# Attention with a gate: projection work of a step in three large parts instead of six smaller ones, and three score-maximum blocks placed between the scores

**Profile.** One profiled execution on the slowest core, in us unless ns is written; L12 is line 12 of the kernel. 1 busy time (PEld: TensorE's weight loads), 2 busy tenths in 40 slices (PEclk: granted clock), 3 DMA queues, 4 the chain that ended last, 5 costly groups with the idle time before them and its releaser, 6 DMA issues.

```text
span 680.9 us, 17693 instructions
## 1 busy us (share of the span) xinstructions
PE 633.0 (93%) x7401; PEld 317.8 (47%) x7401; DVE 521.6 (77%) x884; ACT 439.9 (65%) x589; POOL 219.4 (32%) x180
## 2 busy tenths in 40 slices
PE   2389999999999999999999999999999999999996
PEld 1247533446444454545455454545454544443333
DVE  6986377676888888788788878887887887775657
ACT  3574111118787867787777778687868776767660
POOL 3657301101621232034114112420241135426985
PEclk9879999999999999999999999999999999999999
DMA  8941431230112110221112111202141122023543
GB/s 321 288 120 49 101 102 48 96 110 33 53 55 66 48 64 9 76 62 57 45 45 70 36 65 33 94 10 75 45 136 65 52 71 92 11 76 122 189 144 132
DMA packets 48507, 57.29 MB, mean 84 GB/s; under 512 B 19492, under 2 KB 25900, under 8 KB 48172
## 3 DMA queue, kind: packets, MB, share of 16 engines
q1 hardware_dynamic: 46124, 51.97, 23.8%
q10 hardware_dynamic: 2304, 4.20, 1.7%
HBM read 28.95 MB, written 9.10 MB: 56 GB/s over the span
## 4 chain that ended last, share of the span: by engine, by line
PE 80%; DVE 11%; POOL 2%; issue 2%; ACT 2%; DMA 2%; SPq 0%; ACTq 0%; DVEq 0%
PE accp L881 19%; PE fillp L782 13%; PE fillp L820 11%; PE stp L857 10%; DVE tops L1436 7%; PE stp L939 7%; PE fillp L797 6%; PE fillp L989 4%; PE stp L865 3%; PE fillp L831 2%; POOL qks L1641 1%; PE stp L948 1%; PE stp L738 1%; PE stp L720 1%; DVE stats L1335 1%
## 5 line engine op out<-in xcount | busy, mean ns | idle before, releaser
L1436 DVE TENSOR_REDUCE tops<-fillp 128x4 f32<-128x512 f32 x576 | 371.4, 686 | 108.3 <-PE fillp L820 75.7
L1235 ACT ACTIVATE probs<-stp,exp_scale 128x1024 f32<-128x1024 f32 (+3 forms) x384 | 331.0, 896 | 72.1 <-PE stp L865 58.7
L881 PE MATMUL accp<-probs,va 128*32 128x512 f32 (+3 forms) x1536 | 163.6, 498 | 0.7 <-DVE raw L1472 0.7
L857 PE MATMUL stp<-qks 53*128 53x512 f16 (+3 forms) x768 | 128.3, 329 | 0.2
L820 PE MATMUL fillp<-qks 51*128 51x512 f16 (+3 forms) x832 | 119.4, 313 | 8.4 <-DVE tops L1436 8.4
L782 PE MATMUL fillp<-xs,wqks 128*128 128x256 f16 (+1 forms) x696 | 97.0, 290 | 5.3 <-POOL wqks L1649 5.3
L857 PEld LDWEIGHTS stp<-qks 53*128 53x128 f16 x768 | 37.7, 93 | 96.2 <-issue 57.5
L1629 POOL CAST pieces<-qk 128x512 f16<-128x512 f32 x32 | 19.5, 611 | 194.8 <-ACT qk L1131 194.8
L782 PEld LDWEIGHTS fillp<-xs,wqks 128*128 128x128 f16 x696 | 64.3, 99 | 30.9 <-issue 13.7
L820 PEld LDWEIGHTS fillp<-qks 51*128 51x128 f16 x832 | 42.2, 93 | 73.3 <-DVE tops L1436 64.8
L865 PE MATMUL stp<-maskb,identb 64*128 64x64 bf16 (+1 forms) x1024 | 64.0, 202 | 0.0
(11 more groups left out here) (178 smaller groups left out, 560.1 us busy)
## 6 DMA issues: line engine op xcount, KB each, us to landing
qks<-pieces SPq DMA_DIRECT2D x192, 64.0 KB
g_d<-probs ACTq DMA_DIRECT2D x16, 256.0 KB, 2.0
att<-raw SPq DMA_DIRECT2D x32, 128.0 KB
sc<-inv_d SPq DMA_DIRECT2D x7, 512.0 KB
probs<-in_L_attn_hidden_states SPq DMA_DIRECT2D x2, 1024.0 KB, 11.3
att<-w_qk SPq DMA_DIRECT2D x1, 2048.0 KB, 12.1
wqk<-w_qk SPq DMA_DIRECT2D x8, 256.0 KB, 2.9
xs<-g_d SPq DMA_DIRECT2D x2, 1024.0 KB, 6.5
```

The source lines that it names most:

```text
L857: m = pe.matmul(stp[pairs.n % 2][:, j, 0:w], k_of(u, j, ROWS_ALL, pair, kb * P, (kb + 1) * P), q_of(u, j, ROWS_ALL, pair, (c + 1) * CH - w ...
L881: m = pe.matmul(accp[VC * h:VC * (h + 1), CH - w:CH], va[b][:, kb, g * HG + h, :], probs[(exps.n // 2 - 1) % 3][:, h, 0:w], start=(kb == 0 ...
L1235: act.activation(buf[:, 2 * pair:2 * pair + 2, 0:w], stp[i % 2][:, :, 0:w], ACT.Exp, scale=exp_scale[:, 0:1]).then_inc(s_exp, 1)
L1436: dve.tensor_reduce(tops[:, at:at + CT], bank[:, :].rearrange("p (s n) -> p s n", n=P), AX.X, ALU.max)\
```

**Timings so far.**

| quantity | value |
|---|---|
| time, median of 3 runs | 681.94 us (681.89 to 682.21) |
| time of the profiled execution | 682.82 us |
| its span on the core | 680.9 us |
| mean granted TensorE clock | 0.989 |
| TensorE matmul (PE) busy | 633.0 us, 93% |
| VectorE (DVE) busy | 521.6 us, 77% |
| ScalarE (ACT) busy | 439.9 us, 65% |
| GpSimd (POOL) busy | 219.4 us, 32% |
| chain that ended last: PE, DVE, ACT | 80%, 11%, 2% |
| VectorE reduces of the maxima | 576, 371.4 us busy, mean 686 ns |
| ScalarE copies of Q and K out of PSUM | 58, 33.9 us busy, mean 585 ns |

**Task.**

```python
xn = layernorm(x)                                    # eps 1e-5
q, k, v = split(xn @ w_attn + b_attn, 3)             # 32 heads x 16
scores = einsum('bqhd,bkhd->bhqk', q, k) / 16        # HEAD_DIM = 16
scores = where(rel <= 0, scores + slopes * rel, -inf)
s = einsum('bhqk,bkhd->bqhd', softmax(scores), v) @ w_proj + b_proj
base = xn @ kernel + bias
delta = x_flat @ A_eff.T @ B_eff.T + x_flat @ lora_A_shared.T @ lora_B_shared.T
g = silu(base + delta)
out = x + s * g
```

**Change tried.** Q and K of a step are computed as two parts of 512 columns (units 0 and 4) instead of four of 256 (units 0, 2, 4 and 6); V as one part of four tiles (unit 8) instead of two of two (units 8 and 10). Each part fills one bank and has one copy by ScalarE. In the even units that have no such part now (2, 6 and 10), the pair of blocks of maxima stands between the two score pairs, and no longer behind the second. GpSimd waits for one copy instead of two per 512 columns. The count of matmul columns, of maxima and of exponentials stays.

```diff
-FILL = {0: ("qk", 0), 2: ("qk", 1), 4: ("qk", 2), 6: ("qk", 3), 7: ("neg",), 8: ("v",), 10: ("v",)}
+FILL = {0: ("qk", 0), 4: ("qk", 1), 7: ("neg",), 8: ("v",)}
@@ class Plan
-        self.v = {8: (6 + u, 1)} if trip == 0 and u < 2 else {8: (4 * (u % 2), 2), 10: (4 * (u % 2) + 2, 2)} if after >= 2 else {}
+        self.v = {8: (6 + u, 1)} if trip == 0 and u < 2 else {8: (4 * (u % 2), 4)} if after >= 2 else {}
@@ TensorE, fill
                     for k in range(KT // 2 * part, KT // 2 * (part + 1)):
-                        qk_part(trip, u + 3, at[0] * QUARTER, QUARTER, k)
-                if what == "v" and n in plan.v and part < plan.v[n][1]:
-                    v_part(trip, (u // 2 + 1) % 2, plan.v[n][0], part, plan.v[n][1])
+                        qk_part(trip, u + 3, at[0] * CH, CH, k)
+                if what == "v" and n in plan.v and part < 2:
+                    first, tiles = plan.v[n]
+                    for t in range(part * tiles // 2, (part + 1) * tiles // 2):
+                        v_part(trip, (u // 2 + 1) % 2, first, t, tiles)
@@ TensorE, step
                     scores(0)
-                    if n % 2:
+                    if n not in FILL or FILL[n] == ("neg",):
                         maxes()
                     fill(trip, u, n, plan, 0)
                     fill(trip, u, n, plan, 1)
@@ ScalarE, empty
-                    qk_out(trip, u + 3, at[0] * QUARTER, QUARTER)
+                    qk_out(trip, u + 3, at[0] * CH, CH)
@@ GpSimd, step
-                    split(trip, 2)
+                    split(trip, 1)
```

More of the change, by code:

```diff
@@ L84 @@
 RING = 3
-QUARTER = CH // 2
 PER_FFN = 4
```

**Predicted.** TensorE was taken to bound the kernel; 1.0 us over 11 full steps, 0.6 in two with little V and some 0.4 at the end made about 12 us, taken as 10: 692 us, range 683 to 699.

**Outcome.** The edit cost 4.4% of the run time.

| | before | after |
|---|---|---|
| time, median | 682.08 us (4 runs) | 712.23 us (710.75 to 712.51, 4 runs) |
| ratio to before | | 1.0435, 95% interval 1.0423 to 1.0447 |
| span of the profiled execution | 680.9 us | 710.6 us |
| TensorE busy | 633.0 us, 93% | 630.1 us, 89% |
| VectorE busy | 521.6 us, 77% | 524.2 us, 74% |

A forecast was written before the change was run, and what follows sets the result against it.

The forecast's parts named there:

- held by VectorE through three banks: Between two fills, maxima run without pauses and three banks let TensorE be only some blocks ahead; slower, chance 0.83.
- the cost of a middle step: In each full step, TensorE's added waits for VectorE's maxima, net of the saving, cost 1.0 us.
- the three stretches of a step: Net costs: 0.3 us up to the fill in unit 4, about 0.3 for units 4 to 7, 0.4 for units 8 to 11.
- The count: Unit 4's fill needs a bank freed after eight of ten reduces, at about 291.6, where it began at 291.27.
- The terms as they stand: Whole kernel: 1.0 us over 11 full steps, 0.6 in two with little V, some 0.4 at the end: about 12 us.
- the discount to 10 us: Whole kernel: about 12 us of loss taken as 10, since part of the waits may overlap waits already there.
- The steps outside the middle: Two steps with little V were put at 0.6 us, and the end of the kernel at some 0.4 us.
- The saving: In TensorE's Q/K and V parts, 12 matmuls of 512 columns take 2.66 us against 2.84, saving 0.36 us a step.
- ScalarE lies off the path: ScalarE's fewer copies were said to lie off the path; no size was given.
- The way to a faster kernel: VectorE's backlog stays inside three banks, TensorE keeps 0.36 us a step over 13 steps: 676 us; chance of faster 0.10.

**Why the kernel became slower, and where the prediction was wrong.**

**The main cause.** In the longer stretches without a part, VectorE's reduces of the maxima come in longer unbroken rows, and TensorE waits for the PSUM banks that they hold. In a middle step of 31.54 us TensorE idled 0.71 us before and 2.73 us after, 2.58 of them for VectorE, while the busy times of TensorE and VectorE did not grow (30.83 to 30.64 us and 26.69 to 26.65 us). The step became 33.37 us, and ten such steps make 18.3 of the 30 us. The small parts had been spacers: a part of 1.42 us in nearly every even unit gave VectorE time to reduce the blocks in the three banks. One part of 2.7 us gives nearly the same TensorE time in one piece, but over it VectorE gets no new block, and stood idle for 1.65 and 1.58 us ahead of its first reduces behind the two Q/K parts. Then units without a spacer come; behind the first Q/K part they bring ten reduces in a row (6.55 us). TensorE waited 0.73, 0.65 and 0.73 us ahead of the pairs of blocks in the three units that lost their part. The number of banks was not varied in any run.

**How the parts of the change share it.** With the long parts, but the pairs of blocks left behind the second score pair, the kernel took 706.6 us, 23.9 above the kernel before; with the pairs moved as well, 712.2. With the pairs moved alone, and the parts small, it took 721.7 us, and the same three waits of 0.73, 0.65 and 0.73 us stood ahead of them. So the two edits don't add: each puts blocks of maxima closer together, and what one has bunched the other can't bunch again. The 5.6 us between the first two are not a price per step: the ten middle steps hold 1.4 us of them, the first step 1.6 and the last trip 2.4.

**What is VectorE's pace and what is not.** With reduces of half the length the kernel before took 669.2 us and the changed one 691.2: the loss shrank from 30 to 22 us and did not vanish. The changed kernel then still waited 0.46, 0.39 and 0.46 us a middle step for a bank, although VectorE had idled 0.55 us ahead of the reduces for the first of them, and 0.42 us for ScalarE in two steps of four. With the pairs in their old place too it took 684.7 us, 15.5 above. There TensorE still waited 0.31 us twice a step for a bank, 0.12 us in each step for ScalarE, and 0.57 us more for it in two steps of four and 0.24 us in a third, those in which ScalarE also scales weights. Halving VectorE's work on a block thus took 8 us off the loss. Behind its pace lie the time from a block's matmul to its bank's release, and ScalarE's exponentials. How the loss at full reduces divides between these was not separated.

**The second cause, not foreseen: 4.5 us, once.** Q and K of the first step end earlier in larger parts, so GpSimd began to split the projection weights 4.4 us sooner, right under VectorE's two small instructions that make the negated maxima. They took 2.52 and 1.93 us in place of 0.18 each, and ended within 0.04 us of GpSimd's instructions. TensorE waited 1.67 and 1.32 us behind them. With GpSimd's split held until they were done, they took 0.18 us again and the kernel 707.7 us in place of 712.2. The Trainium skill, in SBUF — State Buffer, section Who interferes with whom, says that a VectorE instruction in a 2-port mode contends with GpSimd for a port pair that they share, that one with two SBUF inputs contends with a GpSimd instruction that reads SBUF, and that the first to issue blocks the other for its whole length. By that rule, the trace agrees for the first of the two: VectorE's instruction started at 176.09 us, behind GpSimd's at 173.12, and ended when GpSimd's did; the second ones both start at 178.64 us, so that the trace does not tell which came first. In the profiled execution TensorE's granted clock also stood at 0.5, the lower level of 1.2 GHz, for 3.4 us from 183.92 us on, 2.0 us behind the end of the second wait. With the split held later no such stretch is in the trace. With the pairs of blocks put back it is absent as well, although the two small instructions took 2.52 and 1.93 us there too, so the stall does not always bring it.

**The steps of the prediction**, which said 692 us (683 to 699), slower at 0.83:

- That TensorE would be held by VectorE through three banks, and that this would make the kernel slower: the right direction, and all new waits but 0.16 us a step are for banks that VectorE holds.
- Its size, the cost of a middle step, was the step that failed. It gave 0.3, 0.3 and 0.4 us for the three stretches of a step, and the trace shows 0.53, 0.67 and 0.63; a step cost 1.83 us and not 1.0. The count looked for the wait in the wrong place. It asked when a bank came free for the next part, but the part in unit 4 started without any wait, and the wait ahead of V stayed as it was (0.25 and 0.26 us). The new waits stand ahead of the moved pairs, 0.73, 0.65 and 0.73 us, for which the prediction had no term. TensorE's idle time grew from 0.27, 0.25 and 0.20 us in the three stretches to 0.89, 0.91 and 0.94 us; with 0.09 us less, 0.01 us more and 0.11 us less busy time, that is the 0.53, 0.67 and 0.63 us.
- The terms as they stand (11 steps at 1.0 us, 2 at 0.6 and 0.4 us at the end) add up to 12.6 us and not to about 12, and the discount to 10 us, because new waits might overlap old ones, went the wrong way.
- The steps outside the middle were put too low: each step with little V lost 1.3 us where 0.6 was said, beside the collision in the first of them, and the first three steps of the last trip lost 0.55, 2.54 and 0.53 us, together 3.6, where 1.0 us for one more full step and some 0.4 us for the end were said.
- The saving was put at 0.36 us a step, from 2.66 us for twelve matmuls of 512 columns, though twelve times the 0.23 us it names would be 2.76 us. Twelve matmuls of 512 columns take 2.70 us from start to start against 2.84 for two times twelve of 256, which is 0.28 us for two parts. A small error.
- That ScalarE lies off the path was right for its copies, whose busy time fell from 33.9 to 24.8 us with nothing gained, and wrong, by little, for its exponentials: TensorE waited 0.16 us for one in the middle step shown, and 0.57 us in two steps of four once the reduces were halved and the pairs of blocks put back.
- GpSimd's collision with VectorE, 4.5 us, stood in no term.
- The way to a faster kernel (a backlog that stays inside the three banks, 676 us) did not occur: even with reduces of half the length the changed kernel lay 22 us above the kernel before with the same reduces.

**What to carry to other kernels.**

Filler work on the bottleneck engine is also a spacer for the engines that empty its buffers: before merging it into fewer, longer pieces, write down for each piece-free unit what each reader needs (here two or four reduces of 0.65 us and two exponentials of up to 1.1 us) against what the bottleneck engine needs for that unit, with the number of banks between them. Moving work between equal neighbours in program order is not free either: moving the same pairs of blocks cost 5.6 us with the long parts and 39.7 us with the small ones. And look at what starts earlier once a transfer or copy ends earlier: it may meet a short instruction on the path.

**What the runs showed of the hardware.**

- A GpSimd instruction of 5.45 us held a VectorE instruction that takes 0.18 us alone for 2.52 us, until the same end within 0.04 us; one of 1.89 us held a second such VectorE instruction for 1.93 us. The same happened in the trace with the pairs of blocks put back (2.52 and 1.93 us) and, with halved reduces, in both traces with long parts (3.05 and 1.93 us). Eight reduces from PSUM beside the later two of the same GpSimd instructions took 5.34 us in the kernel before, 0.67 us each, near their usual 0.65.
- Reduces of 256 in place of 512 elements a partition, from PSUM, took 0.76 us a pair against 1.29.
- A copy by ScalarE of 512 columns took 0.78 us against twice 0.56 for 256 columns each.
- With the small parts kept and only the pairs of blocks moved, a middle step's TensorE busy time was 31.30 us for the same work that took 30.83 us before, beside 2.4 us more idle time; why is open.
